# Rank stage of a graph network kernel: eight running tables built and copied at once, and VectorE two steps ahead

### Which function is being tuned?

```python
for gnn in (gin, gat, sage3, edge_mlp):             # each over the same src, dst
    h = maximum(layernorm(x), 0)
    x = x + gnn(h, src, dst, ...)
# the last one also reads the edges' own 64 features:
h = relu(concat([x[src], edge_attr]) @ W1a + b1a) @ W1b + b1b
agg = segment_sum(h, dst) / clip(segment_sum(1, dst), 1)
```

### What does the change do?

- The running tables of a whole step are made in nine regions of one PSUM bank (49 columns each, region c being the table before chunk c). A first matmul starts all nine with the table at the end of the last step, less the carry; then chunk c's matmul adds its edges to the regions c + 1 to 8 at once, its right side being repeated by a broadcast. ScalarE copies all nine in one instruction, and the eight look-ups of the step follow.
- The carry is worked out from region 4 straight in PSUM, in the middle of `prepare`; its matmul is folded into the first one of the next step. The copy to `seen` and the separate carry matmul are gone.
- TensorE's order in a step is: running tables; the matmuls with edge attributes; counts and `same`; look-ups. The small matmuls on blank data, one for each chunk (L622), are gone. The tables and the attributes' results have banks of their own (three half-step banks in turn).
- VectorE makes the matrices of step n + 1 as before, but places the edges of step n - 1 after it, where it had placed those of step n. The one-hot of the source tiles has three buffers for that.
- ScalarE has three copies in a step where it had eleven. The counts of edges come out as nodes by tiles, so a transpose behind the stage is gone.

```diff
-HOT = 2 * HALF + TILES + P + P + 1
+HOT = 2 * HALF + 2 * P
...
-        t_all = held[:, 256:256 + 4 * 32].bitcast(fp16)
-        t_sb = [[t_all[0:SPAN, 64 * (2 * k + c):64 * (2 * k + c) + TILES] for c in range(2)] for k in range(2)]
-        units, tile_of = (held[0:SPAN, 1000 + k:1001 + k] for k in range(2))
+        t_all = held[:, 1600:1600 + 2 * 224].bitcast(fp16)
+        t_sb = [t_all[:, 448 * k:448 * k + (BODY + 1) * TILES].rearrange("p (c n) -> p c n", n=TILES) for k in range(2)]
+        carried = held[:, 2060:2060 + P // 2].bitcast(fp16)
+        units, tile_of = (held[:, 1000 + k:1001 + k] for k in range(2))
         twice = held[0:TILES, 1008:1008 + SPAN]
-        carry_b = held[0:TILES, 1128:1192].bitcast(bf16)[:, 0:SPAN]
-        low, seen, over = (held[0:TILES, 1192 + 64 * k:1192 + 64 * k + TILES] for k in range(3))
+        low, over = (held[0:TILES, 1192 + 64 * k:1192 + 64 * k + TILES] for k in range(2))
...
-            ("vector", lambda e, _: e.tensor_scalar(carry_b, twice, float(-UNIT), None, op0=ALU.mult), 1),
+            ("vector", lambda e, _: e.memset(carried, 0.0), 1),
+            ("vector", lambda e, _: e.tensor_scalar(carried[0:TILES, 0:SPAN], twice, float(-UNIT), None, op0=ALU.mult), 1),
+            ("vector", lambda e, _: e.tensor_copy(carried[HALF:SPAN, 0:TILES], ident[HALF:SPAN, HALF:SPAN]), 1),
+            ("vector", lambda e, _: e.tensor_copy(carried[HALF:SPAN, HALF:SPAN], ident[HALF:SPAN, HALF:SPAN]), 1),
             ("vector", lambda e, _: e.memset(t_all, 0.0), 1),
-            ("vector", lambda e, _: e.tensor_copy(t_sb[0][0][0:TILES, :], high_i), 1),
-            ("vector", lambda e, _: e.tensor_copy(t_sb[0][1][0:TILES, :], high_i), 1),
+            ("vector", lambda e, _: e.tensor_copy(t_sb[0][0:TILES, 0:BODY, :], high_i.unsqueeze(1).broadcast_to([TILES, BODY, TILES])), 1),
...
+            by_source = [room(BODY * TILES // 2).bitcast(bf16).rearrange("p (c n) -> p c n", c=BODY) for _ in range(3)]
             same = [room(BODY * P // 2).bitcast(bf16).rearrange("p (c n) -> p c n", c=BODY) for _ in range(2)]
-            turned = [room(BODY * P // 2).bitcast(fp16)[0:SPAN, :] for _ in range(2)]
+            turned = [room(BODY * P // 2).bitcast(fp16) for _ in range(2)]
...
-            def terms(k, c):
-                return psum[:, 3 + 2 * k + c // 4, (c % 4) * D:(c % 4 + PAIR) * D]
-
-            by_low = slice(2 * HALF + TILES + P, 2 * HALF + TILES + 2 * P)
-            by_dst, by_src, by_both = slice(0, SPAN), slice(2 * HALF, 2 * HALF + TILES), slice(2 * HALF, 2 * HALF + TILES + P)
+            def half_bank(n, half):
+                return 3 + (2 * n + half) % 3
+
+            running = psum[:, 6, 0:(BODY + 1) * TILES].rearrange("p (c n) -> p c n", n=TILES)
+            by_dst, by_lane, by_low = slice(0, 2 * HALF), slice(2 * HALF, 2 * HALF + P), slice(2 * HALF + P, 2 * HALF + 2 * P)
 
             with nc.Block() as block:
                 @block.sync
@@ -663,7 +663,8 @@
 
                     load_drow(0)
                     for n in range(STEPS):
-                        e.wait_ge(s_step, n + 1)
+                        if n >= 2:
+                            e.wait_ge(s_terms, n - 1)
                         e.dma_start(attr[n % 2], t["attr_pairs"][:, n * (SLOTS * P):(n + 1) * (SLOTS * P)]).then_inc(s_attr[n % 2], 16)
                         if n + 1 < STEPS:
                             load_drow(n + 1)
@@ -675,51 +676,54 @@
                         keep_awake(e, psum[:, 1 + n % 2, BODY * TILES:512], n < 2)
 
                     def one(i, k, n):
+                        e.wait_ge(s_early, n + 1)
+                        if n:
+                            e.wait_ge(s_table, n)
+                            e.wait_ge(s_carry, n)
+                        e.matmul(running, lhsT=carried, rhs=t_sb[1 - k][:, BODY:BODY + 1, :].broadcast_to([P, BODY + 1, TILES]),
+                                 start=True, stop=True)
+                        for c in range(BODY):
+                            last = e.matmul(running[:, c + 1:BODY + 1, :], lhsT=hot[k][:, c, by_dst],
+                                            rhs=by_source[n % 3][:, c, :].unsqueeze(1).broadcast_to([P, BODY - c, TILES]),
+                                            start=False, stop=True, skip_group_check=True)
+                        last.then_inc(s_update, 1)
+
+                        e.wait_ge(s_attr[k], 16 * i + 16)
+                        for c in range(0, BODY, PAIR):
+                            half, at = c // 4, c // PAIR * P
+                            if c % 4 == 0 and 2 * n + half >= 3:
+                                e.wait_ge(s_row, 2 * n + half - 2)
+                            last = e.matmul(psum[:, half_bank(n, half), c % 4 * D:(c % 4 + PAIR) * D], lhsT=attr[k][:, at:at + P],
+                                            rhs=W["edge"][:, :, :].rearrange("p c n -> p (c n)"), start=True, stop=True)
+                        last.then_inc(s_terms, 1)
+
                         e.wait_ge(s_hot, n + 1)
                         e.wait_ge(s_pick, n + 1)
-                        e.wait_ge(s_row, n + 1)
-                        e.wait_ge(s_attr[k], 16 * i + 16)
                         for c in range(BODY):
-                            if c % PAIR == 0:
-                                at = c // PAIR * P
-                                e.matmul(terms(k, c), lhsT=attr[k][:, at:at + P], rhs=W["edge"][:, :, :].rearrange("p c n -> p (c n)"),
-                                         start=True, stop=True)
-                            e.matmul(look(k)[:, c, :], lhsT=same[k][:, c, :], rhs=hot[k][:, c, by_src], start=True, stop=False)
-                            keep_awake(e, psum[:, 1 + k, BODY * TILES:512])
-                            e.wait_ge(s_table, BODY * n + c + 1)
-                            e.matmul(psum[:, 0, 192:192 + TILES], lhsT=hot[k][:, c, by_low], rhs=hot[k][:, c, by_src], start=False, stop=True,
+                            e.matmul(psum[:, 0, TILES:2 * TILES], lhsT=hot[k][:, c, by_lane], rhs=hot[k][:, c, 0:TILES], start=False, stop=True,
                                      skip_group_check=True)
-                            update = e.matmul(psum[0:SPAN, 0, 0:TILES + P], lhsT=hot[k][:, c, by_dst], rhs=hot[k][:, c, by_both],
-                                              start=False, stop=True, skip_group_check=True)
-                            if c == BODY - 1:
-                                e.wait_ge(s_carry, n + 1)
-                                update = e.matmul(psum[0:SPAN, 0, 0:TILES], lhsT=carry_b, rhs=over_b, start=False, stop=True,
-                                                  skip_group_check=True)
-                            update.then_inc(s_update, 1)
-                            last = e.matmul(look(k)[:, c, :], lhsT=turned[k][:, c * P:(c + 1) * P], rhs=t_sb[k][c % 2],
-                                            start=False, stop=True)
+                            e.matmul(psum[:, 0, 192:192 + TILES], lhsT=hot[k][:, c, by_low], rhs=by_source[n % 3][:, c, :], start=False, stop=True,
+                                     skip_group_check=True)
+                            e.matmul(look(k)[:, c, :], lhsT=same[k][:, c, :], rhs=by_source[n % 3][:, c, :], start=c == 0, stop=False,
+                                     skip_group_check=True)
+                        e.wait_ge(s_table, n + 1)
+                        for c in range(BODY):
+                            last = e.matmul(look(k)[:, c, :], lhsT=turned[k][:, c * P:(c + 1) * P], rhs=t_sb[k][:, c, :],
+                                            start=False, stop=True, skip_group_check=True)
                         last.then_inc(s_step, 1)
                     rounds_of(STEPS // 2, steps(one))
 
                 @block.scalar
                 def _(e):
-                    e.sem_inc(s_row, 2)
-                    e.sem_inc(s_table, 1)
-
                     def one(i, k, n):
-                        for c in range(BODY):
-                            e.wait_ge(s_update, BODY * n + c + 1)
-                            if c == BODY // 2 - 1:
-                                e.copy(seen, psum[0:TILES, 0, 0:TILES]).then_inc(s_seen, 1)
-                            e.copy(t_sb[k if c < BODY - 1 else 1 - k][(c + 1) % 2][HALF:SPAN, :],
-                                   psum[HALF:SPAN, 0, 0:TILES]).then_inc(s_table, 1)
-                            if c == 4:
-                                e.wait_ge(s_sent[k], BODY * 16 * i)
-                            if c in (4, BODY - 1):
-                                half = c // 4 if c == BODY - 1 else 0
-                                last = e.copy(rows[k][:, 4 * half:4 * half + 4, 0:D],
-                                              psum[:, 3 + 2 * k + half, :].rearrange("p (c n) -> p c n", c=4))
-                        last.then_inc(s_row, 1)
+                        e.wait_ge(s_update, n + 1)
+                        e.wait_ge(s_step, n + 1)
```

(81 more changed lines are left out.)

### What does the profiler show before the change?

One profiled execution on the slowest core, in us unless ns is written; L12 is line 12 of the kernel. 1 busy time (PEld: TensorE's weight loads), 2 busy tenths in 40 slices (PEclk: granted clock), 3 DMA queues, 4 the chain that ended last, 5 costly groups with the idle time before them and its releaser, 6 DMA issues. The chain is left out here.

```text
span 9002.9 us, 128684 instructions
## 1 busy us (share of the span) xinstructions
PE 5898.6 (66%) x34171; PEld 3962.2 (44%) x34171; DVE 5984.3 (66%) x16408; ACT 2894.0 (32%) x6377; POOL 2852.7 (32%) x3176
## 2 busy tenths in 40 slices
PE   4565655655565456665677106886999977777769
PEld 3343433444344212222223106775445556666659
DVE  6666666666566459999766788998110247777769
ACT  0121222222222246775455106885000013333322
POOL 0455555555555447000000000000000035555555
PEclk9655555555555568998999558997999989998989
DMA  3222222222222596553997795763777867776777
GB/s 98 72 78 76 76 76 77 76 75 77 72 77 76 208 388 204 163 168 101 355 417 287 299 401 158 216 215 114 237 246 233 274 172 182 185 184 181 185 133 236
DMA packets 1051172, 1608.45 MB, mean 179 GB/s; under 512 B 112793, under 2 KB 700846, under 8 KB 1037052
## 3 DMA queue, kind: packets, MB, share of 16 engines
q1 hardware_dynamic: 764484, 1183.12, 40.2%
q0 software_dynamic: 111328, 277.62, 9.9%
q10 hardware_dynamic: 174682, 139.54, 5.7%
HBM read 1180.70 MB, written 419.13 MB: 178 GB/s over the span
## 5 line engine op out<-in xcount | busy, mean ns | idle before, releaser
L797 POOL DMA_INDIRECT bucketed<-arena,wide x1563 | 1537.1, 983 | 1472.3 <-issue 760.2
L2252 PE MATMUL psum<-wide,arena 128*128 x4160 | 841.8, 344 | 384.2 <-DVE arena L2303 260.0
L690 PE MATMUL psum<-arena 128*128 128x49 bf16 x1568 | 356.9, 228 | 1047.6 <-ACT wide L714 633.9
L2165 POOL DMA_INDIRECT arena<-table,src_i x832 | 808.3, 972 | 590.6 <-PE psum L2266 391.2
L965 PE MATMUL psum<-arena 128*128 128x512 bf16 x2304 | 713.1, 444 | 420.4 <-DVE arena L913 254.2
L714 ACT CAST wide<-psum 49x49 f16<-49x49 f32 x1568 | 313.2, 200 | 2094.6 <-remote 1002.6
L2252 PEld LDWEIGHTS psum<-wide,arena 128*128 128x128 f32 x4160 | 682.5, 219 | 532.6 <-issue 475.9
L685 PE MATMUL psum<-w_edge,arena 128*128 128x256 f32 x1568 | 877.0, 660 | 0.0
L2303 DVE TENSOR_SCALAR arena<-wide,tile_first 128x128 f32 x2080 | 562.1, 310 | 394.5 <-issue 165.9
L913 DVE TENSOR_SCALAR arena<-sums 128x512 bf16<-128x512 int16 x2304 | 801.6, 348 | 0.0
L2093 POOL DMA_DIRECT2D table<-wide x13 | 9.6, 738 | 2407.4 <-DVE wide L1992 2407.4
(11 more groups left out here) (500 smaller groups left out, 12852.4 us busy)
## 6 DMA issues: line engine op xcount, KB each, us to landing
arena<-halved SPq DMA_DIRECT2D x441, 384.0 KB, 3.8
arena<-adjacency SPq DMA_DIRECT2D x98, 1568.0 KB, 7.8
adjacency<-wide SPq DMA_DIRECT2D x588, 256.0 KB
arena<-adjacency SPq DMA_DIRECT2D x196, 640.0 KB, 3.9
arena<-bucketed POOLq DMA_DIRECT2D x208, 528.0 KB, 6.1
arena<-adjacency SPq DMA_DIRECT2D x111, 768.0 KB, 7.9
halved<-arena SPq DMA_DIRECT2D x147, 384.0 KB, 7.8
wide<-bucketed ACTq DMA_DIRECT2D x208, 256.0 KB
```

The source lines that it names most:

```text
L690: e.matmul(psum[:, 0, 192:192 + TILES], lhsT=hot[k][:, c, by_low], rhs=hot[k][:, c, by_src], start=False, stop=True, skip_group_check=True)
L797: e.indirect_dma_start(bucketed, bass.IndirectOffsetOnAxis(ap=places[k][0:size, c:c + 1], axis=0), rows[k][0:size, c, :], None).then_inc(s ...
L2165: e.indirect_dma_start(ring[:, k, c, :], None, table, bass.IndirectOffsetOnAxis(ap=src_i[:, chunk:chunk + 1], axis=0)).then_inc(s_got[k], 16)
L2252: e.matmul(flat[:, ds((chunk & 3) * 512 + 2048, P)], lhsT=hot[:, i % 8, :], rhs=table_in[:, ds(tile * P, P)], start=False, stop=True, skip ...
```

### What were the times without the change?

| | us |
|---|---|
| time, median of 3 runs | 8130.4 (8123.66 to 8131.88) |
| the profiled execution's own time (span) | 9002.9 |
| rank stage in the profiled execution, about 240 to 3020 | 2780, 14.2 for each of 196 steps |

### What was predicted before the run?

The prediction took the TensorE-ScalarE relay to bound the rank stage: 10.5 to 11 us a step instead of 14.2 gave 3.4 x 196 = 670 us profiled, taken as 430 us. Forecast 7700 us, between 7480 and 7970.

### Faster or slower?

New time over old: 1.0052, so slower.

| | before | after |
|---|---|---|
| time, median us | 8131.1 (4 runs, 8123.7 to 8135.5) | 8172.6 (4 runs, 8158.8 to 8186.4) |
| ratio | | 1.0052, 95% interval 1.0036 to 1.0068 |
| span of the profiled execution, us | 9002.9 | 8183.0 |
| first to last scatter of the rank stage in it, us | 250.0 to 3023.6 | 254.1 to 2333.3 |

The kernel became slower by 0.5%, about 42 us (29 to 55), and not faster by 430 us. That one is what the kernel after has to be compared with.

A forecast was written before the change was run, and what follows sets the result against it.

The forecast's parts named there:

- first step: Rank stage: a relay of TensorE adds, ScalarE copies and TensorE look-ups, eight times a step, sets the 14.3 us step.
- this gap: Whole kernel: the profiled execution is 872.5 us over the time; part of the late copies may be the profiler's.
- The share: Rank stage: part of the profiled gain discounted for possible profiler effects, taking 430 us of 670 us.
- the whole 670 us: Rank stage: gain in the profiled execution, 3.4 us a step over 196 steps.
- The floors of the new step: Rank stage, per step: GpSimd 10.3 us, VectorE 9.6, TensorE about 8.1, or about 11 at the low clock.
- The strongest way to the other side: Rank stage: copies never late unprofiled, step already GpSimd's 10.3 us, low-clock TensorE limits at 11 us; 8270 us, slower 0.06.

### Why was the prediction wrong?

**What bounded the stage.** The prediction took the relay of TensorE and ScalarE (add, copy, look up, eight times in each step) for the limit, and read a step of 14.3 us. This first step failed. Its cost was real in one profiled execution only. The relay was not the limit: with every copy of the running table done twice the kernel before took 8116.6 us against 8126.6 for the unchanged one timed beside it. GpSimd was: its eight scatters of 0.958 us and the 0.3 us of issue between them make 10.1 us, and with one more GpSimd operation of 0.785 us in each step the time rose by 98 us (0.50 us a step: less than the whole operation, since it took the place of one of the gaps). The step of 14.3 us and ScalarE's late copies (waits of up to 9.0 us) were in one profiled execution alone, 872.5 us longer than the time; what made them late there stays open. In a second one (span 8123.6 us, as long as the time) the same kernel did 48 steps in 500 us, and GpSimd waited for another engine for 3.0 us of them. The prediction saw this gap and wrote off about a third of the gain for it; all of it had to be written off. The share was a guess that no row carried. A trace whose stage is longer than the unprofiled time allows can't carry a sum, whatever its rows say: 9002.9 - 8130.4 = 872.5 us was more than the whole 670 us that were to be won.

**The floors of the new step.** The forecast was 10.5 to 11 us, with GpSimd as the nearest floor at 10.3. GpSimd was the limit, and the step was 10.7 us in the trace. That the 10.7 us fell into the range is in part luck: what lay between floor and step was longer scatters (1.02 us each in that stretch), a term that the forecast did not have. And the old step was 10.4 us, not 14.2, so 3.4 us a step of gain became a loss of 0.3 us.

**The main cause of the loss: scatters stretched by VectorE.** Over the stage the same 1563 scatters kept GpSimd busy for 1527.4 us before and for 1587.1 us after, 59.7 us more; the idle time ahead of them, with the wait for the first, is the same (730.9 and 732.0 us). From the first to the last scatter the stage takes 2023.3 us before and 2079.2 us after, and the rest of the program 6100.3 and 6103.8 us. So the growth of scatter time makes up the whole difference of these two traces (59.4 us of span; this execution of the changed kernel took 8184.7 us, its median is 8172.6). The lines of the whole page, before (second execution), after, and after with an operand of each of two VectorE operations moved to PSUM:

```profile
L797 POOL DMA_INDIRECT bucketed<-arena,wide x1563 | 1527.4, 977 | 730.9 <-issue 717.1
```

```profile
L805 POOL DMA_INDIRECT bucketed<-arena,wide x1563 | 1587.1, 1015 | 732.0 <-issue 715.2
```

```profile
L808 POOL DMA_INDIRECT bucketed<-arena,wide x1563 | 1497.4, 958 | 736.4 <-issue 685.2
```

A scatter of 958 ns grows where it meets two VectorE operations: `same` (eight multiplications of a comparison by a mask, both bf16 in SBUF) and `turned` (one operation over 1024 columns from SBUF to SBUF, in 0.53 us). With the second operand of `same` alone taken from PSUM, the changed kernel takes 8151.9 us and a scatter 989 ns. With a factor of `turned` taken from PSUM too, it takes 8107.2 us instead of 8172.6, although `turned` takes 0.73 us longer, and only 7 of 1563 scatters are over 1.0 us long. Without the stretch the changed kernel is level with the old one, and no faster: the kernel before with `same` alone so edited takes 8104.2 us. The Trainium skill, GPSIMD Engine Reference, Key points, says of GpSimd that it "Shares its SBUF interfaces with VectorE", with contention where VectorE runs in a two-port mode or has two SBUF inputs. For two inputs the trace agrees: in `same`, which had two, the stretch of 0.53 us in the mean for scatters started 1.1 to 1.3 us ahead of `turned` went to 0.00 us with one. `turned` had one tensor from SBUF all along; whether the mode in which it ran or the memory of its factor made the difference no run separates.

**Why the change stretches them more.** This is settled in part. In both kernels VectorE runs the same two operations once a step, but the mean stretch of a step is 0.15 us before ((977 - 958) ns x 8) and 0.46 us after. At least two things changed with them. VectorE's step is now tied to the scatters: the row buffer is filled when those of two steps earlier have landed (ScalarE waits 9.1 us a step for that, 2.4 us before), TensorE's attribute matmuls wait for that, the look-ups come behind them, and VectorE behind the look-ups. And `turned` is written over 128 partitions instead of 113. The distance between the starts of the two alone does not explain it: of the scatters that started from 0.15 us ahead of `turned` to 0.05 us behind its start, 33 in the kernel before were stretched by 0.02 us in the mean and 50 in the changed one by 0.48 us. With the second operand of `same` from PSUM in both kernels, 59 such scatters were stretched by 0.00 us in the kernel before and 48 by 0.40 us in the changed one, so `same` does not make this difference either. The width put back alone was not run, nor was the place of the buffers or the order of VectorE's operations, so the width stays a guess. What makes the longest ones (2.5 us) is open too: the stage has 22, all started 1.15 to 1.16 us ahead of `turned`, and the kernel before has none.

**The strongest way to the other side.** The prediction gave it as a stage that is at GpSimd's 10.3 us already, with TensorE's clock held low once its small matmuls on blank data are gone. Its first half was what happened. Its second half was not: in 600 us of the stage the mean granted clock rose from 0.66 to 0.73 of full speed, between the two levels of 1.2 and 2.4 GHz, while TensorE's busy time fell from 449.4 to 326.9 us, and TensorE waited for ScalarE in every step (233.3 us in 47 waits in 500 us), so it was not the limit. Slower had been given a chance of 6%, and it deserved most of it.

### What carries over to other kernels?

Compare the profiled execution's span with the measured time before reading any wait, and where they differ by more than the gain in question, ask first what the stage would be without the waits; the engine whose work then fills the step is the limit. Here that sum (eight scatters of 0.98 us with 0.30 us between two) stood in the first trace already. Where GpSimd's scatters set the pace, a longer VectorE operation can be the better one if it leaves the scatters alone: operands moved to PSUM made one of them more than twice as long (1.265 us instead of 0.53) and the changed kernel 0.7 to 0.8% faster (8107.2 against 8172.6 us; 0.9979 against 1.0052 of the kernel before). When such a limit is found, work has to come off GpSimd (fewer or larger scatters, which no run here tried) before anything else is worth making shorter.

### What did the runs show of the hardware?

- A scatter of 128 rows of 528 bytes takes 0.958 us on GpSimd, with 0.3 us ahead of it in which GpSimd waits for nothing shown. It grew to as much as 2.53 us when it met the two VectorE operations. With an operand of each from PSUM it took 0.958 us in the mean, though VectorE was then busy for 551 us of 600.
- Which scatters are stretched hangs on a tenth of a microsecond. In the kernel after, 90 that started 2.4 to 2.6 us ahead of `turned`, at or before about the start of an addition of 49 x 392 elements with two SBUF inputs, were not stretched, and 8 that started 2.3 us ahead, within it, were, by 0.17 us; 26 that started 0.4 us into `turned` were not, and 43 that started 0.1 to 0.2 us into it were, by 0.24 us.
- A profiled execution can be 10.7% longer than the time of the kernel, with waits that no other run shows. One of eight here was so; the other seven were within 0.3% of the median of their kernel.
- TensorE's mean granted clock was higher (0.73 against 0.66 in 600 us of the stage) in the kernel without the blank matmuls, although TensorE was busy for 326.9 us there and for 449.4 us with them. Which part of the new order did it was not tested.
